# A two-round graph network with layernorm: prologue reordered, results of round 2 taken one block sooner

**Profiler page.** One profiled execution on the slowest core, in us unless ns is written; L12 is line 12 of the kernel. 1 busy time (PEld: TensorE's weight loads), 2 busy tenths in 40 slices (PEclk: granted clock), 3 DMA queues, 4 the chain that ended last, 5 costly groups with the idle time before them and its releaser, 6 DMA issues.

```text
span 1150.0 us, 15476 instructions
## 1 busy us (share of the span) xinstructions
PE 1045.0 (91%) x3895; PEld 510.2 (44%) x3895; DVE 890.6 (77%) x2171; ACT 763.1 (66%) x1904; POOL 780.0 (68%) x791
## 2 busy tenths in 40 slices
PE   4899999999999999999937889999999999999990
PEld 2444444444544444444413444544445444444430
DVE  6888988888889888788845777778777777777872
ACT  1586589897988978899655865555555555554341
POOL 5777777766667675676027257777777777777765
PEclk9999999999989999899978989999999999999995
DMA  6798789998899988999756644544444444443410
GB/s 186 236 304 297 253 269 342 323 324 308 261 337 331 340 300 264 315 352 329 276 191 181 203 143 128 136 131 137 121 134 140 129 138 132 125 132 110 115 53 31
DMA packets 118173, 246.09 MB, mean 214 GB/s; under 512 B 24762, under 2 KB 49193, under 8 KB 118084
## 3 DMA queue, kind: packets, MB, share of 16 engines
q1 hardware_dynamic: 89764, 193.51, 49.3%
q0 software_dynamic: 25088, 49.87, 15.9%
q10 hardware_dynamic: 3232, 1.72, 0.6%
HBM read 143.64 MB, written 102.93 MB: 214 GB/s over the span
## 4 chain that ended last, share of the span: by engine, by line
PE 43%; DVE 17%; ACT 15%; DMA 12%; issue 7%; POOL 4%; SPq 1%; DVEq 0%; POOLq 0%; ACTq 0%
ACT lnbuf L762 9%; DMA out_rows<-lnbuf 6%; PE psN L594 5%; DMA lnbuf<-in_x 4%; PE psR L577 4%; PE psR L579 4%; PE psI L595 4%; DVE st L870 4%; PE psI L596 4%; PE psZ L598 4%; PE psZ L599 4%; PE psZ L597 4%; PE psR L581 4%; PE psV L627 2%; PE psH L613 2%
## 5 line engine op out<-in xcount | busy, mean ns | idle before, releaser
L762 ACT ACTIVATE lnbuf<-lnbuf,small 128x128 f32<-128x128 f32 (+1 forms) x784 | 320.8, 486 | 10.9 <-DVE small L1030 10.5
L439 POOL DMA_INDIRECT srcbuf<-h_rows,pos x196 | 194.0, 990 | 118.8 <-issue 57.9
L471 POOL DMA_INDIRECT out_rows<-h,idx x196 | 200.8, 1024 | 86.2 <-issue 58.2
L439 POOL DMA_INDIRECT srcbuf<-in_x,idx x192 | 191.3, 996 | 95.2 <-issue 58.6
L439 POOL DMA_INDIRECT dstbuf<-in_x,idx x192 | 184.9, 963 | 58.5 <-issue 57.0
L748 ACT ACTIVATE rn<-rn,bias 128x512 f32<-128x512 f32 x98 | 70.7, 722 | 159.5 <-DVE rn L993 159.2
L870 DVE BATCH_NORM_STATS2 st<-lnbuf 128x6 f32<-128x256 f32 x392 | 148.1, 418 | 19.7 <-DMA lnbuf<-in_x 19.7
L736 ACT ACTIVATE rn<-psR,bias 128x512 f32<-128x512 f32 x98 | 66.7, 681 | 108.0 <-PE psR L585 107.6
L1007 DVE TENSOR_TENSOR dd<-zz,dd 128x512 f32<-128x512 f32 x98 | 67.9, 692 | 79.5 <-ACT zz L743 79.4
L964 DVE TENSOR_TENSOR_SCAN aT<-same,aT,psS 128x512 f32<-128x512 bf16 x96 | 122.2, 1273 | 6.5 <-PE psS L553 6.5
L595 PE MATMUL psI<-aT,WA 128*128 128x512 f32 x196 | 104.9, 618 | 0.0
(11 more groups left out here) (192 smaller groups left out, 1861.1 us busy)
## 6 DMA issues: line engine op xcount, KB each, us to landing
lnbuf<-in_x SPq DMA_DIRECT2D x97, 512.0 KB, 6.9
out_rows<-lnbuf SPq DMA_DIRECT2D x97, 512.0 KB, 6.5
same<-rows_d SPq DMA_DIRECT2D x98, 128.0 KB
h_rows<-srcbuf SPq DMA_DIRECT2D x49, 256.0 KB, 4.9
xd_spill<-dstbuf SPq DMA_DIRECT2D x49, 256.0 KB, 5.2
h_rows<-rows SPq DMA_DIRECT2D x49, 256.0 KB
deg_rep<-deg_d SPq DMA_DIRECT2D x49, 256.0 KB, 3.3
dstbuf<-xd_spill SPq DMA_DIRECT2D x49, 256.0 KB, 2.8
```

The costliest lines, as they stand in the source:

```text
L439: nc.gpsimd.indirect_dma_start(out=buf[:, tcol(t)], out_offset=None, in_=rows_of, in_offset=bass.IndirectOffsetOnAxis(ap=index(t), axis=0) ...
L471: nc.gpsimd.indirect_dma_start(out=out, out_offset=bass.IndirectOffsetOnAxis(ap=idx[:, 2, c:c + 1], axis=0), in_=h1[:, tcol(c)], in_offset ...
L762: last = nc.scalar.activation(lnbuf[s % LN_RING][0:n, r, :], lnbuf[s % LN_RING][0:n, r, :], ACT.Identity, bias=small[v][0:n, 4, c:c + 1], ...
```

**Old kernel.**

| | before |
|---|---|
| median of 3 runs | 1151.46 us (1149.87 to 1152.62) |
| profiled execution | 1151.81 us, span 1150.0 us |
| TensorE busy | 1045.0 us (91%) |
| VectorE busy | 890.6 us (77%) |
| GpSimd busy | 780.0 us (68%) |
| ScalarE busy | 763.1 us (66%) |
| chain that ended last | PE 43%, DVE 17%, ACT 15%, DMA 12%, issue 7%, POOL 4% |

**Task.**

```python
deg = segment_sum(ones, dst);  has_msg = deg > 0
h = x
for t in range(2):
    m   = concat(h[src], h[dst]) @ W_msg[t].T + b_msg[t]
    agg = segment_sum(m, dst)
    ir, iz, inn = split(agg @ W_ih[t].T + b_ih[t])
    hr, hz, hn  = split(h @ W_hh[t].T + b_hh[t])
    r = sigmoid(ir + hr);  z = sigmoid(iz + hz);  n = tanh(inn + r * hn)
    h = where(has_msg, (1 - z) * n + z * h, h)
return layernorm(x + h)        # over the 128 features
```

**Change tried.** In the prologue, the eight statistics pieces of the first two layernorm tiles move from the head of VectorE's work to behind the bias rows of round 1. The bias columns are made before the list work ends. TensorE makes the first weight product before it turns the index lists and the second right behind them; the lists go to other banks (`idx_bank`), and the bias product does so too and is read out sooner. `gates(0)` runs before block 1's rows are turned. In round 2 `back(g - 1)` moves into `gates(g)`, between the n and the z products; `final_row` and `y_stats` take block b-1 instead of b-2, behind `add_input`; `y_root` runs in one piece at the end of each even step; `f_apply` takes block b-3 instead of b-4.

```diff
@@ -45,7 +45,7 @@
     QUADS = SUBS // QUAD
     LISTS = 10
     assert FULL - P > 16 and (FULL - P) % 16 and C1 // 32 * 32 <= (FULL - P) // 16 * 16
-    assert SUBS - QUADS * QUAD == 2
+    assert SUBS - QUADS * QUAD == 2 and LAST % 2 == 0
     ROOT_STEPS = 12
     GUESS = float(0x5f3759df - (1 << 30) - (1 << 22))
     STAT_STEP = [-1] * EARLY + [s * (NB + MORE) // (SUBS - EARLY) for s in range(SUBS - EARLY)]
@@ -264,6 +264,9 @@
         def unit_tiles(u):
             return range(u * UNIT, min(NT, (u + 1) * UNIT))
 
+        def idx_bank(k):
+            return psI[:, 0:2 * P] if k == 2 else psV[:, k * 2 * P:(k + 1) * 2 * P]
+
         def rank(c):
             return P if c == 0 else C1
 
@@ -520,29 +523,28 @@
             turn_ih(0, 1, psD)
             turn_hh(0, psR)
             nc.tensor.transpose(psH[:, 0:16], brow[0:16, :], ident[0:16, 0:16]).then_inc(b_turned, 1)
+            pe.wait_ge(w_copied, 2)
+            mult_msg(0, 0, psZ)
             pe.wait_ge(idx_f, 1)
             for k, f in enumerate((f_src, f_node, f_out)):
                 for c in range(2):
-                    to = (psZ, psN, psI)[k]
-                    last = nc.tensor.transpose(to[:, c * P:(c + 1) * P], f[:, c * P:(c + 1) * P], ident)
+                    last = nc.tensor.transpose(idx_bank(k)[:, c * P:(c + 1) * P], f[:, c * P:(c + 1) * P], ident)
             last.then_inc(idx_t, 1)
+            mult_msg(0, 1, psN)
             pe.wait_ge(ends_ready, 1)
             for k, f in enumerate((f_local, f_head)):
                 for c in range(2):
-                    last = nc.tensor.matmul(psV[0:1, (2 * k + c) * P:(2 * k + c + 1) * P],
+                    last = nc.tensor.matmul(psS[0:1, (2 * k + c) * P:(2 * k + c + 1) * P],
                                             f[:, c * P + P - 1:c * P + P], ident, start=True, stop=True)
             last.then_inc(ends_row, 1)
-            pe.wait_ge(idx_ready, 1)
             pe.wait_ge(bm_ready, 1)
-            pe.wait_ge(w_copied, 2)
-            mult_msg(0, 0, psZ)
-            mult_msg(0, 1, psN)
+            pe.wait_ge(w_copied, 3)
+            mult_bias(0, psR)
             pe.wait_ge(carry_row, 1)
             for c in range(2):
                 last = nc.tensor.matmul(psH[:, c:c + 1], carry[0:1, c * P:(c + 1) * P], ones_f[0:1, 0:1],
                                         start=True, stop=True)
             last.then_inc(carry_in, 1)
-            mult_bias(0, psI)
 
             def turn_src(g):
                 k = g % RING
@@ -594,6 +596,8 @@
                 nc.tensor.matmul(psN[:, :], WH[t][:, 2 * P:3 * P], h, start=True, stop=True).then_inc(n_done, 1)
                 nc.tensor.matmul(psI[:, :], WA[t][:, n_], aT[v][:, :], start=False, stop=False)
                 nc.tensor.matmul(psI[:, :], WD[t][:, n_], dhT[v][:, :], start=False, stop=True).then_inc(i_done, 1)
+                if t == 1 and b >= 1:
+                    back(g - 1)
                 nc.tensor.matmul(psZ[:, :], WH[t][:, P:2 * P], h, start=False, stop=False)
                 nc.tensor.matmul(psZ[:, :], WA[t][:, z_], aT[v][:, :], start=False, stop=False)
                 nc.tensor.matmul(psZ[:, :], WD[t][:, z_], dhT[v][:, :], start=False, stop=True).then_inc(z_done, 1)
@@ -671,8 +675,8 @@
 
             turn_src(0)
             turn_dst(0)
-            pe.wait_ge(w_taken, 2)
-            pe.wait_ge(w_copied, 3)
+            pe.wait_ge(w_taken, 3)
+            gates(0)
             for g in range(2 * NB):
                 if g + 1 < NB:
                     turn_src(g + 1)
@@ -681,12 +685,13 @@
                     turn_src(g + 1)
                 if g == NB:
                     pe.wait_ge(w_taken, 5)
-                gates(g)
+                if g >= 1:
+                    gates(g)
                 if g < 9:
                     spare(g)
                 if g in UNIT_OF:
                     find_rows(UNIT_OF[g])
-                if g >= 1 and g != NB:
+                if 1 <= g < NB:
                     back(g - 1)
                 if g == LAST:
                     back(g)
@@ -828,13 +833,13 @@
                 search(g)
                 ln_apply(g, 0, 4)
                 sigmoid_r(g)
-                if b >= 4:
-                    f_apply(b - 4)
+                if b >= 3:
+                    f_apply(b - 3)
                 ln_apply(g, 4, 10)
                 tanh(g)
                 ln_apply(g, 10, None)
                 sigmoid_z(g)
-            for b in range(NB - 4, NB):
+            for b in range(NB - 3, NB):
                 f_apply(b)
 
         @block.vector
@@ -872,7 +877,6 @@
                     if j == SUB // 2 - 1:
                         last.then_inc(ln_bn, 1)
 
-            piece_stats([(s, j) for s in range(EARLY) for j in range(SUB // 2)])
             dve.wait_ge(lists_in, LISTS * 16)
             for c in range(2):
                 n = rank(c)
@@ -887,6 +891,13 @@
             link(nc.vector.tensor_tensor(f_same2, f_dst2, near[:, :, 2:P + 2], ALU.is_equal))
             nc.vector.scalar_tensor_tensor(out=f_out, in0=f_same, scalar=SKIP, in1=f_node,
                                            op0=ALU.mult, op1=ALU.add).then_inc(idx_f, 1)
+            dve.wait_ge(b_turned, 1)
+            link(nc.vector.tensor_copy(bcol, psH[:, 0:16]))
+            for t in range(2):
+                for c in range(2):
+                    last = nc.vector.tensor_copy(bm_rep[t][:, c, :],
+                                                 bcol[:, 2 * t + c:2 * t + c + 1].broadcast_to([P, 6]))
+            last.then_inc(bm_ready, 1)
             for c in range(2):
                 nc.vector.tensor_scalar(f_head[:, tcol(c)], f_dst[:, tcol(c)], near[:, c, 0:1], None,
                                         ALU.is_equal)
@@ -896,26 +907,19 @@
                                                     ALU.mult, ALU.add)
             last.then_inc(ends_ready, 1)
             dve.wait_ge(idx_t, 1)
-            for k, a in enumerate((psZ, psN, psI)):
-                last = nc.vector.tensor_copy(idx[:, k, :], a[:, 0:NT])
-            nc.vector.tensor_scalar(srcq[:, :], psZ[:, 0:NT], 0.25, None, ALU.mult).then_inc(idx_ready, 1)
-
-            dve.wait_ge(b_turned, 1)
-            link(nc.vector.tensor_copy(bcol, psH[:, 0:16]))
-            for t in range(2):
-                for c in range(2):
-                    last = nc.vector.tensor_copy(bm_rep[t][:, c, :],
-                                                 bcol[:, 2 * t + c:2 * t + c + 1].broadcast_to([P, 6]))
-            last.then_inc(bm_ready, 1)
+            for k in range(3):
+                last = nc.vector.tensor_copy(idx[:, k, :], idx_bank(k)[:, 0:NT])
+            nc.vector.tensor_scalar(srcq[:, :], idx_bank(0)[:, 0:NT], 0.25, None, ALU.mult).then_inc(idx_ready, 1)
+
             def take(to, from_, n):
                 dve.wait_ge(w_mult, n)
                 return nc.vector.tensor_copy(to, from_).then_inc(w_taken, 1)
 
+            take(WA[0][:, :], psZ[:, 0:3 * P], 1)
             dve.wait_ge(ends_row, 1)
-            link(nc.vector.tensor_copy(ends[0:1, :], psV[0:1, :]))
+            link(nc.vector.tensor_copy(ends[0:1, :], psS[0:1, :]))
             nc.vector.tensor_tensor_scan(carry[0:1, 1:2 * P + 1], ends[0:1, 2 * P:4 * P], ends[0:1, 0:2 * P], 0.0,
                                          ALU.mult, ALU.add).then_inc(carry_row, 1)
-            take(WA[0][:, :], psZ[:, 0:3 * P], 1)
             take(WD[0][:, :], psN[:, 0:3 * P], 2)
             dve.wait_ge(carry_in, 1)
             link(nc.vector.tensor_copy(carry_col, psH[:, 0:2]))
@@ -936,7 +940,8 @@
                 return nc.vector.tensor_copy(bias[t][:, 3:4], bcol[:, h + 2:h + 3])
 
             def bias_rows(t, n):
-                take(bias_f[0:6, :], psI[0:6, 0:3 * P] if t == 0 else psV[0:6, 0:3 * P], n)
+                if t == 1:
+                    take(bias_f[0:6, :], psV[0:6, 0:3 * P], n)
                 dve.wait_ge(w_taken, n)
                 rem = bias_f
                 for k in range(3):
@@ -950,6 +955,7 @@
                 return nc.vector.scalar_tensor_tensor(out=WB[t][:, :], in0=part[2][0:6, :], scalar=sel[0:6, 2:3],
                                                       in1=pick[1][0:6, :], op0=ALU.mult, op1=ALU.add)
 
+            take(bias_f[0:6, :], psR[0:6, 0:3 * P], 3)
             for t in range(2):
                 gate_bias(t)
 
@@ -1151,6 +1157,7 @@
             scan_src(0)
             scan_dst(0)
             bias_rows(0, 3).then_inc(w_ready, 1)
+            piece_stats([(s, j) for s in range(EARLY) for j in range(SUB // 2)])
             for b in range(NB):
                 if b >= 1:
                     update(b - 1)
@@ -1201,34 +1208,29 @@
             times_deg(0)
             for b in range(NB):
                 g = NB + b
-                m = (b - 3) // 2
                 if b >= 1:
                     update(g - 1)
                 if b + 1 < NB:
                     scan_src(g + 1)
                     times_deg(b + 1)
                 search(g)
```

(20 more changed lines are left out.)

**Forecast.** After the prologue, TensorE was taken to bound most of the time, with the tail a chain of root, scaling and scatters. Sum: 1151.5 - 2.5 (prologue) - 5.2 (tail) = 1143.8 us, range 1139.5 to 1149.

**Effect.** Run time stayed within half a per cent, down by 0.22%.

| | before | changed |
|---|---|---|
| median, runs taken in turn | 1151.95 us (1149.87 to 1154.62, 10 runs) | 1148.54 us (1147.68 to 1152.97, 10 runs) |
| ratio, 95% interval | | 0.9978 [0.9968, 0.9987] |
| profiled execution | | 1148.1 us, span 1146.3 us |
| TensorE / VectorE busy | 1045.0 / 890.6 us | 1053.9 / 890.4 us |

The kernel is faster, by 2.5 us (1.5 to 3.7) where 7.7 were forecast. The 2.5 us are the ratio's, which goes by all runs; the two medians lie 3.4 us apart, inside the same interval. TensorE does the same 3895 matmuls in 8.9 us more: some of them run at a lower clock.

The account below looks back on a forecast made before the run.

Parts of the forecast that it names:

- the prologue: Start of the kernel: statistics leave the chain through GpSimd's gathers, so gathers and second gates come 2.5 us earlier; about 2.5 survives.
- the body of round 2: Round 2 between its start and tail: TensorE busy 110.00 of 110.00 us late in the round, so no change.
- the tail: End of round 2, root, scaling and scatters: block 47's result comes inside the last step, worth about 5.2 us.
- the cost of the moved work: Round 2's transposes only move within TensorE's busy time, no change; first gates finish earlier, which cannot be kept: no cost counted.
- counter-case: Round 2: one-piece 2.6 us root delays VectorE every second step, TensorE loses 12 us over 24 steps; 1156 us, slower 0.06.

**Why the prediction was wrong in size.**

The change made the kernel 2.5 us faster (ratio 0.9978 [0.9968, 0.9987]), and 7.7 us were forecast: 2.5 in the prologue, none in the body of round 2, 5.2 in the tail. The step that failed is the cost of the moved work, put at nothing in both places: in the body of round 2, where two steps became 3.1 us longer, and for the first gates ahead of block 1's rows, which left nothing of the prologue's 2.5 us. The main cause of the shortfall is that the change gives back what it wins in two places: at the start of round 2, where a root and a scaling moved into steps in which the streamed layernorm had already filled VectorE and ScalarE, and in the prologue, where the first gates ahead of block 1's rows use up the gain of the earlier gathers. With that one root and scaling a step later the kernel took 1145.4 us, 5.8 us less than before (ratio 0.9950 [0.9934, 0.9966]). With the prologue alone and the first gates back in their old place it took 1147.7 us (0.9976 [0.9963, 0.9989]); with them ahead, 1151.24 us (1.0006 [0.9990, 1.0021]). The two repairs together were not run.

**The tail: right.** The forecast was that block 47's result inside the last step brings the last scatters some 5.2 us forward. From the last z sigmoid to the last scatter's start the trace has 18.74 us, 24.23 before. Of these 5.5 us 0.4 come from the z sigmoid itself, which stands that much later behind the moved transposes; the same 0.4 us count against the change in steps 51 to 53, below.

**The body of round 2: wrong.** The forecast took one window late in the round, where TensorE is busy 110.00 of 110.00 us, for the whole round, and concluded that the moved work costs nothing. From step 53 on that is so: 445.8 us to the last step, 445.6 before. But steps 51 to 53 take 31.19 us instead of 28.10. In step 51 VectorE makes the last two roots of the streamed layernorm, and the change puts the first root of the results behind them, three times 2.5 us of linked steps; in step 52 ScalarE has 28 layernorm applies ahead of its z sigmoid, 10.8 us of them, and the change puts the scaling of block 0 into that step, 1.64 us. ScalarE starts late, has no gap from 650.93 to 664.43 us, and TensorE waits for the end of it. With the scaling alone moved back a step the 31.19 us became 28.77, with the root as well 27.44. The forecast's counter-case, a root that makes TensorE wait in every second step, named one of the two parts, the smaller by these traces, and not where it bites: it happens once, where the root meets other work.

That TensorE's new wait in the middle of the gates (2.8 us, for the update) is not the cause was shown by putting the transposes of that one step back behind the z products: the kernel took 1148.58 us, as changed, and the wait came back behind the gates. The chain runs through ScalarE, and TensorE only shows it.

**The prologue: the right link, the wrong sum.** The forecast was that gathers 2.5 us earlier bring the second gates forward by as much, and that the first gates, done sooner still, neither win nor cost anything. The gathers came 3.8 us earlier: VectorE takes up the index lists at 9.05 us instead of 13.87, since it is free not only of the 2.74 us of statistics but also of the 2.2 us for which it had waited for their rows. The second gates came 3.1 us earlier, at 41.78 us. But the first gates ahead of block 1's rows do cost something, and it is the order that costs. Block 1 is turned behind them. VectorE, which has nothing else to do, waits 5.87 us for that, takes up block 1's scan at 35.81 us and works from there without a wait up to the z sigmoid of step 1. Its first gate step stands behind this scan and comes at 38.83 us, against 35.07 with the first gates behind block 1's turn. ScalarE shows the same order: the evacuation of block 1 stands before its first r sigmoid, which comes at 38.09 us instead of 36.17 before, although its sums are ready at 28. The 3.8 us of VectorE are the whole distance between the z sigmoids of step 1, 54.66 us with the gates ahead (54.08 before the change) and 50.85 with them behind. An estimated 1.7 of the 3.8 us are TensorE's clock inside the first gates: from their bias product on they take 7.7 us, with pairs of matmuls of up to 1.91 us, where they take 6.0 with the gates behind, at 1.02 us a pair.

The half clock of the second gates, which is easier to see, is not where the time went. TensorE waits 3.01 us for block 2's rows and runs its next three products in 5.05 us instead of 2.67: pairs of 1.92 us instead of 1.02, the lower of its two levels (1.2 and 2.4 GHz); the granted clock from 36 to 46 us is 0.69, against 1.00 before. The Trainium skill's page "TensorE: Matmul & The Clock Gate" (Part 1: The HAM clock gate) says that the lower level is the default and that activity releases it; the trace agrees, with 1.92 us a pair after the wait and 1.02 in full work. But in the traces of the five kernels that have the first gates ahead these three products took 3.8 to 5.2 us, and the z sigmoid of step 1 came 18.8 to 18.9 us behind VectorE's scan of block 1 in every one.

The old prologue runs at the lower clock at times, too: in the trace of before TensorE waited 1.70 us for block 2's rows and stayed at full clock, in that of the kernel with the round 2 part alone, which has the same prologue, it waited 2.61 us and the three products took 4.37 us. At step 4 the two traces are 0.3 us apart. So the start of the second gates in a single trace is a poor base for a sum of 2.5 us.

**What to carry to other kernels.**

Before work is moved by a step, look at the step that it lands in, not at the mean of the round: where a streamed side task has its own peaks, work that is free in 45 steps can meet one of them in a single step and cost more than half of what it wins. Work that TensorE does ahead of the order in which the other engines take their turns is not ahead: see what stands before its consumer in that engine's own order, and which of TensorE's other work, here the turn of block 1, now comes later. Time the halves of a change apart; here a half that was worth nothing held a gain of 2.8 us and one reordering that used it up.

**What was not expected of the hardware.**

How long TensorE waited did not tell at which clock it came back. At the same place, ahead of block 2's turn, a wait of 1.70 us left its pairs of products at 1.02 us each (the kernel before), while waits of 3.01 us (the changed kernel) and of only 1.34 us (the changed kernel with the first root and scaling a step later) were both followed by a pair of 1.92 us:

```profile
40.65 1.12 PE L565 MATMUL psD<-idw,dstbuf 128*128 128x128 f32 x4 [1.34 <-DMA dstbuf<-in_x,idx]
41.56 1.92 PE L579 MATMUL psR<-hT,WH 128*128 128x512 f32 x2
```

The last two had waited another 0.76 us for VectorE shortly before, the first had not; no run separates this from the rest. And the traces of five kernels with the same prologue lie up to 3 us apart at step 4 (2.0 us sooner to 1.0 us later than before), as far apart as the ends of their first gates.
